# Moving PSUM tiles in natural batch order, with the sort by adapter done where the high and low parts of u are made

**Trace summary.** How to read it: one execution, slowest core, us unless ns; L and a number is a source line. 1 busy time by engine, 2 the same in 40 slices (tenths; PEclk the granted TensorE clock), 3 DMA queues, 4 the chain that set the end, 5 groups by cost and what they waited for, 6 DMA issues and landing times.

```text
span 74.8 us, 2150 instructions
## 1 busy us (share of the span) xinstructions
PE 69.2 (93%) x359; PEld 56.4 (75%) x359; DVE 39.9 (53%) x121; ACT 46.4 (62%) x124; POOL 27.4 (37%) x68
## 2 busy tenths in 40 slices
PE   5999999899989999999999999999999999999800
PEld 2229989799968888888888888888888888888500
DVE  3248859699888599915943213396495311300000
ACT  2954799968885995649851552993993263336320
POOL 6547878789405999991007300000000000000000
PEclk9999999999999999999999999999999999999996
DMA  0899999999999403446996444443344435333423
GB/s 0 190 291 401 391 397 355 365 372 412 405 399 405 195 11 96 109 114 146 248 380 208 116 109 111 111 101 96 86 105 105 109 91 125 89 90 111 140 61 88
DMA packets 7921, 14.46 MB, mean 193 GB/s; under 512 B 1664, under 2 KB 2240, under 8 KB 7904
## 3 DMA queue, kind: packets, MB, share of 16 engines
q1 hardware_dynamic: 7280, 12.78, 53.7%
q0 software_dynamic: 288, 1.05, 5.0%
q10 hardware_dynamic: 336, 0.46, 1.9%
HBM read 9.56 MB, written 4.72 MB: 191 GB/s over the span
## 4 chain that ended last, share of the span: by engine, by line
PE 79%; DVE 7%; DMA 3%; issue 3%; DVEq 2%; ACT 1%; ACTq 0%
PE z_ps L802 37%; PE u_ps L802 29%; PE u_ps L755 11%; DMA head_sb<-head 3%; DVE blocks L223 2%; DVEq L189 1%; ACT z_tile L467 1%; DVE u_raw L240 1%; PE rows_ps L755 1%; PE slots_ps L755 1%; DVEq L223 0%; DVE in_slot L612 0%; ACT u_hi L522 0%; DVE onehot L589 0%; DVE pos_row L581 0%
## 5 line engine op out<-in xcount | busy, mean ns | idle before, releaser
L645 DVE TENSOR_TENSOR u_lo<-u_raw,u_hi 128x512 fp32r<-128x512 f32 x17 | 12.2, 722 | 17.2 <-ACT u_hi L480 17.0
L360 POOL TENSOR_TENSOR w_raw<-w_raw,eye_sb 128x128 f32<-128x128 f32 x20 | 13.8, 718 | 9.7 <-DMA w_raw<-w 5.8
L802 PE MATMUL z_ps<-w_hi,u_hi 128*128 (+1 forms) x40 | 15.5, 392 | 0.3 <-ACT u_hi L522 0.3
L802 PE MATMUL z_ps<-w_lo,u_hi 128*128 (+1 forms) x40 | 15.4, 389 | 0.0
L755 PE MATMUL u_ps<-blocks,x_all 128*128 128x128 f32 x120 | 14.6, 278 | 0.3 <-issue 0.3
L755 PEld LDWEIGHTS u_ps<-blocks,x_all 128*128 128x128 f32 x120 | 13.8, 192 | 1.3 <-DMA x_all<-x 0.9
L480 ACT CAST u_hi<-u_raw 128x512 fp32r x19 | 11.8, 621 | 4.8 <-issue 4.7
L802 PE MATMUL u_ps<-w_lo,u_hi 128*128 x32 | 12.5, 389 | 0.0
L802 PE MATMUL u_ps<-w_hi,u_hi 128*128 x32 | 12.5, 389 | 0.0
L443 ACT COPY u_raw<-u_ps 128x128 f32 x48 | 9.3, 280 | 4.0 <-PE u_ps L755 3.4
L630 DVE TENSOR_TENSOR w_lo<-w_raw,w_hi x16 | 10.8, 737 | 1.5 <-ACT w_hi L458 1.5
(11 more groups left out here) (78 smaller groups left out, 47.2 us busy)
## 6 DMA issues: line engine op xcount, KB each, us to landing
out<-z_tile SPq DMA_DIRECT2D x66, 64.0 KB, 1.6
x_all<-x SPq DMA_DIRECT2D x14, 256.0 KB, 4.6
w_raw<-w SPq DMA_DIRECT2D x6, 512.0 KB, 6.8
w_raw<-w SPq DMA_DIRECT2D x4, 256.0 KB, 5.5
w_raw<-w POOLq DMA_DIRECT2D x2, 512.0 KB, 5.6
x_all<-x SPq DMA_DIRECT2D x4, 128.0 KB, 5.9
out<-z_tile ACTq DMA_DIRECT2D x6, 64.0 KB, 2.0
tab_sb<-tab ACTq DMA_DIRECT2D x1, 68.0 KB, 2.0
```

Of the source, the lines that this page charges most:

```text
L360: nc.gpsimd.tensor_tensor(at, at, ident, ALU.add).then_inc(eye_added, 1)
L645: v.tensor_tensor(by_chunk(u_lo[:, t % U_RING, :]), u_raw[:, :, bass.ds(start, P)], by_chunk(u_hi[:, t % U_RING, :].bitcast(F32)), ALU.sub ...
L802: return nc.tensor.matmul(z_bank(t)[:], u_part[:, u, c * P:(c + 1) * P], chunk_of(w_part, k, c), start=first, stop=last)
```

**Old kernel.**

- time, median of 3 runs: 76.96 us (76.88 to 77.09)
- time of the profiled execution: 77.13 us
- span in the profile: 74.8 us
- TensorE matmul busy (PE): 69.2 us, 93%
- ScalarE busy (ACT): 46.4 us, 62%
- VectorE busy (DVE): 39.9 us, 53%
- GpSimd busy (POOL): 27.4 us, 37%
- chain of waits, share of the span: PE 79%, DVE 7%, DMA 3%, issue 3%
- ACT u_raw<-u_ps, 128x128 pieces, L443: 48 instructions, 280 ns each
- ACT u_hi<-u_raw, 128x512, L480: 19 instructions, 621 ns each
- ACT z_tile<-u_ps, 128x512, L467: 8 instructions, 586 ns each
- DVE u_lo<-u_raw,u_hi, 128x512, L645: 17 instructions, 722 ns each
- PE u_ps<-blocks,x_all (mix), L755: 120 instructions, 278 ns each
- granted TensorE clock: 0.992 of full speed over the span

**Computes.**

```python
# x: (64, 32, 512); itok_B_3_7: adapter of each batch (values 3..7); itok_B_0_15: condition of each batch (0..15)
def reference(x, itok_B_3_7, itok_B_0_15, L0_cond_weight, L1_cond_weights):
    w = L0_cond_weight[itok_B_3_7]                 # (64, 512, 512)
    x = x + jnp.einsum('bsi,boi->bso', x, w)
    W = L1_cond_weights[itok_B_0_15]               # (64, 32, 32)
    x = x + jnp.einsum('bct,bcd->bdt', x, W)
    return x
```

**Modification.** Each natural tile leaves PSUM with one instruction into natural order. The meta table holds the four first columns of each sorted tile (an empty slot points at 32 zeroed columns), and `u_hi` and `u_lo` of a tile are made by four instructions each, every one from one batch's 32 columns of each chunk. The matmul and the copy for `pos_row` are gone, and the counting on VectorE comes after three of its blocks instead of before the first. Three natural tiles (13, 14, 15) are mixed in halves instead of two; the small table matmuls come after natural tiles 3 and 6 instead of 1 and 4; GpSimd makes one more of the first adapter's low chunks; products after the first wait for `w_lo` only behind their four u_hi x w_hi matmuls.

```diff
@@ -22,30 +22,30 @@
 MIN_TILES = BATCH // SLOTS
 MAX_TILES = (BATCH + ADAPTERS * (SLOTS - 1)) // SLOTS
 ALL_SLOTS = MAX_TILES * SLOTS
-U_COLS = ROWS + (SLOTS - 1) * CH
+U_COLS = ROWS + CH
 
 U_BANKS = 4
 W_RING = 4
 U_RING = 3
 Z_RING = 8
 Z_BANKS = 4
-WARM_UP, AFTER_POS = 7, 2
-
-
-
-PAIR = (NAT - 2, NAT - 1)
+WARM_UP = 9
+
+
+
+TRIO = (NAT - 3, NAT - 2, NAT - 1)
 
 
 TO_DVE = (10, 11)
-TO_ACT = tuple(n for n in range(PAIR[0]) if n not in TO_DVE)
+TO_ACT = tuple(n for n in range(TRIO[0]) if n not in TO_DVE)
 
 
 BY_BOTH = 2
-BY_POOL = (0, 1, 2, 4, 6, 8, 10, 12, 14, 15)
+BY_POOL = (0, 1, 2, 4, 6, 8, 9, 10, 12, 15)
 BY_DVE = tuple(range(BY_BOTH)) + tuple(n for n in range(NAT) if n not in BY_POOL)
 
 
-EYE_AFTER, COUNTS_AFTER, ROWS_AFTER = 3, 1, 4
+EYE_AFTER, COUNTS_AFTER, ROWS_AFTER = 3, 3, 6
 
 
 FIRST_AFTER = 13
@@ -53,7 +53,7 @@
 
 
 HI_AFTER = {9: 3}
-LO_BY_POOL, LO_BY_DVE = (0,), (1, 2, 3)
+LO_BY_POOL, LO_BY_DVE = (0, 2), (1, 3)
 
 
 H_ALL = 0
@@ -71,7 +71,8 @@
 T_END = T_W1 + CONDS * CH
 
 
-M_START, M_PLACE, M_NEXT, M_WIDTH = 0, 1, 2, 4
+
+M_COLS, M_NEXT, M_PLACE, M_WIDTH = 0, SLOTS, SLOTS + 1, SLOTS + 2
 
...
 
-        def pair_bank(i, h):
-
-            return ((slots_ps, rows_ps), (u_ps[PAIR[0] % U_BANKS], u_ps[PAIR[1] % U_BANKS]))[h][i]
-
-        def places(which, n):
-
-            return fours(which, pos_row, SLOTS * n, ROWS - CH)
-
-        def moved_half(copy, i, h, at):
+        def trio_bank(i, h):
+
+            return ((z_ps[1], slots_ps, rows_ps), [u_ps[n % U_BANKS] for n in TRIO])[h][i]
+
+        def moved_half(copy, i, h):
+
+            return copy(of_tile(TRIO[i])[:, halves(h)], by_chunk(trio_bank(i, h)[:])[:, halves(h)])
+
+        def of_tile(n):
+
+            return u_raw[:, :, n * P:(n + 1) * P]
+
+        def of_slot(parts, t, j, chunks):
+
+            return by_chunk(parts[:, t % U_RING, :])[:, chunks, j * CH:(j + 1) * CH]
+
+        def high_parts(t, at, chunks=slice(0, CHUNKS)):
 
             for j in range(SLOTS):
-                last = copy(u_raw[:, halves(h), bass.ds(at[j], CH)],
-                            by_chunk(pair_bank(i, h)[:])[:, halves(h), j * CH:(j + 1) * CH])
+                last = nc.scalar.copy(of_slot(u_hi, t, j, chunks), u_raw[:, chunks, bass.ds(at[j], CH)])
+            return last
+
+        def low_parts(t, at, chunks=slice(0, CHUNKS)):
+            for j in range(SLOTS):
+                last = nc.vector.tensor_tensor(of_slot(u_lo, t, j, chunks), u_raw[:, chunks, bass.ds(at[j], CH)],
+                                               of_slot(u_hi, t, j, chunks).bitcast(F32), ALU.subtract)
             return last
 
         def z_bank(t):
@@ -247,11 +254,10 @@
         def columns(h):
             return slice(h * STEPS // 2, (h + 1) * STEPS // 2)
 
-        def numbers(which, t, count=1):
-
-            row = fours(which, meta[:].rearrange("o t m -> o (t m)"), M_WIDTH * t, ROWS - CH, M_WIDTH * count)
-            return [(row[i], nc.s_assert_within(row[i + M_NEXT], 0, ADAPTERS - 1))
-                    for i in range(0, M_WIDTH * count, M_WIDTH)]
+        def numbers(which, t):
+
+            row = fours(which, meta[:].rearrange("o t m -> o (t m)"), M_WIDTH * t, ROWS, SLOTS + 1)
+            return row[:SLOTS], nc.s_assert_within(row[M_NEXT], 0, ADAPTERS - 1)
...
@@ -287,11 +293,11 @@
                              ).then_inc(chunk_landed[c], 16)
             load_chunk(0)
             load_chunk(1)
-            for n in range(FIRST_AFTER, PAIR[0]):
+            for n in range(FIRST_AFTER, TRIO[1]):
                 load_x(n)
             load_chunk(2)
             for h in range(2):
-                for i, n in enumerate(PAIR):
+                for i, n in enumerate(TRIO[1:]):
                     sp.dma_start(x_all[:, n, columns(h)], x[n * P:(n + 1) * P, columns(h)]
                                  ).then_inc(x_half_landed[h][i], 16)
             load_chunk(3)
...
         @prog.gpsimd
         def _(pool):
-            nc.gpsimd.memset(col_32[:], float(CH)).then_inc(col_set, 1)
             for q in range(4):
...
             eye_first(1)
             eye_first(2)
             lo_first(0)
+            lo_first(2)
             eye_first(3)
             pool.wait_ge(meta_ready, 1)
             n_used = total(pool, 1, 1, ADAPTERS)
...
 
             def out_of_psum(n):
-                if n == 0:
-                    act.wait_ge(pos_ready, 1)
-                at = places(ENG.Activation, n)
                 act.wait_ge(u_ready, n + 1)
-                for j in range(SLOTS):
-                    last = nc.scalar.copy(u_raw[:, :, bass.ds(at[j], CH)],
-                                          by_chunk(u_ps[n % U_BANKS][:])[:, :, j * CH:(j + 1) * CH])
-                last.then_inc(act_moved, 1)
+                nc.scalar.copy(of_tile(n), by_chunk(u_ps[n % U_BANKS][:])).then_inc(act_moved, 1)
...
-            def u_high(t, start):
+            def u_high(t, at):
 
                 if t >= U_RING:
                     act.wait_ge(z_ready, t - U_RING + 1)
-                nc.scalar.copy(by_chunk(u_hi[:, t % U_RING, :]), u_raw[:, :, bass.ds(start, P)]
-                               ).then_inc(u_hi_ready, 1)
-
-            def step(t, start, new):
+                high_parts(t, at).then_inc(u_hi_ready, 1)
+
+            def step(t, at, new):
 
                 if t + 2 < MAX_TILES:
-                    u_high(t + 2, start)
+                    u_high(t + 2, at)
                 if t + 3 < MAX_TILES:
                     hi_of(t + 3, new)
                 z_out(t)
-                return numbers(ENG.Activation, t + 3)[0] if t + 3 < MAX_TILES else (None, None)
...
             made = 0
             for n in TO_ACT:
-                if n == TO_ACT[-1]:
-                    at = places(ENG.Activation, PAIR[0])
                 out_of_psum(n)
                 if n == EYE_AFTER:
                     make_eye()
                 while made < HI_AFTER.get(n, 0):
                     hi_first(made)
                     made += 1
-
-
-            act.wait_ge(pair_ready, 1)
-            moved_half(nc.scalar.copy, 0, 0, at).then_inc(act_half_moved, 1)
+            act.wait_ge(meta_ready, 1)
+            at, new = numbers(ENG.Activation, 0)
+
+
+            for i in range(2):
+                act.wait_ge(trio_ready, i + 1)
+                moved_half(nc.scalar.copy, i, 0).then_inc(act_half_moved, 1)
             act.wait_ge(raw_end_zeroed, 1)
             act.wait_ge(dve_moved, len(TO_DVE))
             act.wait_ge(act_moved, len(TO_ACT))
-            act.wait_ge(act_half_moved, 1)
+            act.wait_ge(act_half_moved, 2)
             act.wait_ge(dve_half_moved, 1)
-            for c in range(CHUNKS // 2):
-                nc.scalar.copy(u_hi[:, 0, c * P:(c + 1) * P], u_raw[:, c, 0:P]).then_inc(u_hi_chunk, 1)
-            act.wait_ge(pair_ready, 3)
-            moved_half(nc.scalar.copy, 0, 1, at).then_inc(act_half_moved, 1)
+            high_parts(0, at, halves(0)).then_inc(u_hi_half, 1)
+            for i in (1, 2):
+                act.wait_ge(trio_ready, 4 + i)
+                moved_half(nc.scalar.copy, i, 1).then_inc(act_half_moved, 1)
+            act.wait_ge(act_half_moved, 4)
+            act.wait_ge(dve_half_moved, 2)
+            high_parts(0, at, halves(1)).then_inc(u_hi_rest, 1)
             hi_first(CHUNKS - 1)
-            act.wait_ge(meta_ready, 1)
-            (_, new), (start, following) = numbers(ENG.Activation, 0, 2)
-            act.wait_ge(act_half_moved, 2)
-            act.wait_ge(dve_half_moved, 2)
-            u_high(1, start)
+            at, following = numbers(ENG.Activation, 1)
+            u_high(1, at)
             hi_of(1, new)
             hi_of(2, following)
             n_tiles = total(act, 0, MIN_TILES, MAX_TILES)
-            (start, new), = numbers(ENG.Activation, 2)
+            at, new = numbers(ENG.Activation, 2)
             for t in range(MIN_TILES - 1):
-                start, new = step(t, start, new)
-            step_from(MIN_TILES - 1, start, new, out_rows(MIN_TILES - 1))
+                at, new = step(t, at, new)
...
-
             dve.wait_ge(head_landed, 16)
-            mark(v.tensor_scalar(key_own[:], head_i(H_ADAPTER), float(BATCH), head_f(H_ROW), ALU.mult, ALU.add))
-            keyed = mark(v.scalar_tensor_tensor(key_all[:], head_i(H_ALL, BATCH), float(BATCH), head_f(H_SLOT, BATCH),
-                                                ALU.mult, ALU.add))
-            v.tensor_reduce(lowest[:], head_i(H_ALL, BATCH, 1), AX.X, ALU.min).then_inc(lowest_ready, 1)
-            after(keyed)
-            v.scalar_tensor_tensor(before[:], key_all[:], key_own[:], ones([BATCH, BATCH]), ALU.is_gt, ALU.mult,
-                                   accum_out=n_later[:]).then_inc(before_ready, 1)
             cond = two_conds(0, ENG.DVE, 2)
             dve.wait_ge(blocks_zeroed, 4)
             dve.wait_ge(tab_landed, 16)
             slot(0, 2, cond[0])
             slot(0, 3, cond[1]).then_inc(dve_block, 1)
```

(179 more changed lines are left out.)

**After the run.** New time over old: 1.038, so slower.

The kernel after takes 80.03 us (79.31 to 80.42, 4 runs) against 77.03 us: ratio 1.038, 95% interval 1.030 to 1.046. It is about 3 us slower. A run that took over 1.5% more than the fastest of its kernel is left out of the ratios in this document, though not of the medians. The profiled execution took 79.31 us with a span of 77.3 us, 2.5 us longer than the span before. TensorE is busy 69.8 us (69.2 before), so most of what came is idle time. The mean granted clock is lower (0.976 of full speed, 0.992 before), but in both profiles it is 90% or more in every slice up to the last matmul and falls only in slices behind it, so the clock isn't the reason.

The account below looks back on a forecast made before the run. The prediction took TensorE to bound the kernel from 21.5 us to the end, so only an earlier start of the products could gain: 0.32 + 0.2 = about 0.5 us less, 76.4 us, range 75.9 to 77.1.

Parts of the forecast that it names:

- The products start earlier: Ahead of the first product matmul: an earlier mix and less idle TensorE together take about 0.5 us off.
- an earlier start of the mix: Before the mix at 5.30 us: without counting and pos matmul ahead, block 0 comes earlier, giving about 0.2 us.
- the idle time between mix and products: From 21.19 to 21.51 us: three half tiles run while u's first half is finished, removing nearly all 0.32 us.
- The waiting in product tile 0 stays at 0.39 us: Inside product tile 0: the 0.39 us wait stays, as four pieces for u_hi's second half and u_lo also come late.
- The steady stage of 2.72 us a tile leaves room: During the products: four pieces, about 0.8 us a tile on ScalarE and 0.9 on VectorE, fit within 2.72 us.
- The strongest way to end slower: At product tile 3, ScalarE's four weight casts delay u_hi; TensorE waits 0.3 to 0.5 us per adapter: 77.6 us; slower 0.14.

**Why the prediction was wrong.**

I had forecast 76.4 us, half a microsecond less than before, and the kernel took 80.03 us, three more. **The main cause is the load of a tile's numbers from the meta table into registers** (one row of the table for every product tile, read by ScalarE and again by VectorE). The change made it five numbers instead of four, and rows 24 bytes apart instead of 16; on ScalarE its median went from 312 to 742 ns, with 1.12 us and more for every odd tile, and on VectorE it took 587 to 1492 ns instead of 343 to 597. With these loads put alone into the kernel before, that kernel took 80.02 us (ratio 1.037, 1.033 to 1.041); with aligned loads of four numbers in the kernel after, which leave out the place of each tile's fourth batch, and the same instructions otherwise, it took 77.84 us instead of 80.03. Which of the two engines' loads costs more wasn't tried.

The steps of the prediction, one by one:

- **The products start earlier: right, but the term was too small.** I had 0.5 us, 0.2 from an earlier start of the mix and 0.32 from the idle time between mix and products. The trace shows 1.18 us: the mix began 0.49 us earlier (4.81 instead of 5.30 us), a pause of 0.26 us at 14.43 us is gone, the mix is 0.16 us shorter besides, and the idle time fell from 0.32 to 0.05 us. With the loads taken back to four numbers and the pieces to one instruction of 128 neighbouring columns (the sort left out), the kernel took 76.47 us (ratio 0.994, 0.990 to 0.997), with products that start at 20.88 us, 0.63 us earlier than before: so there is a gain, and in the kernel after it was paid away behind it.
- **The waiting in product tile 0 stays at 0.39 us: wrong.** The 0.39 was misread to begin with: it came from a chain of waits whose first piece runs to the end of its last matmul, 0.17 us past the start of tile 2 (27.34 against 27.17 us), and by its start times tile 0 lost 0.22 us before. After, tiles 0 to 4 lose 2.06 us by their start times; 0.93 of it is in tile 0, which takes 3.65 us to the start of tile 1, and 0.71 in tile 3. TensorE waits for `u_hi` of tile 1, which stands behind a load of 1.13 us on ScalarE, and for the low part of the second adapter's weights, which is made by engines that have both fallen behind: with the long loads alone in the kernel before, VectorE began on it at 28.76 instead of 26.17 us, and TensorE waited 1.6 us.
- **"The steady stage of 2.72 us a tile leaves room": this is the step that failed.** I set busy times against the 2.72 us that TensorE takes for a tile: 0.8 us for four pieces on ScalarE instead of 0.62, and about 0.9 instead of 0.72 on VectorE. The work of a step is also its register loads, its address instructions (four a tile instead of one, with a median of 37 ns on ScalarE and 46 on VectorE) and the stores that it issues, none of which counts as busy. I priced the loads at nothing and never looked at their size or layout, though the diff shows both. The middle of the products, from tile 5 on, has room indeed: two tiles take 5.44 us in both kernels. The start, where four casts for the new adapter come in between, and the end, where ScalarE also issues stores, have none: from its last result copy but one to its last, ScalarE took 2.72 us before, which is the period of TensorE, and 3.43 us after (70.02 to 73.45 us), with a load of 1.12 us in it.
- **The end of the kernel was missing from the sum.** In the last steps ScalarE loads two table rows (the tile's numbers and its output rows), makes `u_hi` of a tile that doesn't exist, copies a result and issues two stores of about 0.36 us each. Before, that fitted between two results, and the last copy started 0.03 us after the last matmul; after, it starts 1.94 us after it, of which about 0.8 us hangs on one store issue of 1.16 us in that trace, from a cause that stays open. In the kernel before with the long loads alone the last copy started 0.63 us late (73.51, 74.14), with the four pieces alone 0.54 us. Copying ahead of `u_hi` in these steps alone gave 79.67 us, no clear gain, since the store then came behind `u_hi` and a load. That fits the length of a whole step on ScalarE mattering there, and not the place of the copy in it; a kernel with the stores moved ahead too wasn't tried.
- **The strongest way to end slower was named at the right tile, but too small and for the smaller reason.** I had it as ScalarE bringing `u_hi` of product tile 3 late because of the pieces, 77.6 us. Tile 3 does wait, but for the low part of the weights, and with `u_hi` and `u_lo` in four pieces and nothing else changed the kernel before took 78.45 us (ratio 1.018, 1.012 to 1.024). The pieces thus cost about 1.4 us, and the kernel after with short loads loses the same by them: 77.84 us with four pieces, 76.47 with one instruction.

The account: loads alone +3.1 us, pieces alone +1.4, earlier products -1.2, together 3.3, where 3.0 was measured. The effects add roughly; the third term comes from a single trace, that of the fastest run. Within the kernel after, shortening the loads gave back 2.2 us and then one instruction instead of four 1.4 us, but the traces of those two kernels began their products about 0.6 us later than that of the kernel after, once behind a wait of 0.6 us for x and once behind matmuls that were further apart at the start of the mix. Why they did stays open.

The load's own two changes are told apart as far as this: with rows 32 bytes apart, so that every row starts alike, five numbers took 532 to 752 ns and the ratio fell from 1.038 to 1.016 (1.007 to 1.024, from two runs); with four numbers starting 16-byte aligned they took 304 to 512 ns (median 311), and the ratio was 1.010 (1.005 to 1.015). So both the alignment of odd rows and the fifth number make the load longer. In the kernel's time the part of the alignment rests on those two runs, and that of the fifth number isn't shown, since the intervals of 1.016 and 1.010 overlap. This takes it that the table itself starts on a 16-byte boundary; the addresses weren't read.

**What to carry to other kernels.**

Before adding a value to a row that an engine loads into registers for every tile, look up that load's duration in the trace, keep the row at four numbers that start 16-byte aligned where you can (0.31 us here on ScalarE, against 0.53 us and more aligned and 1.12 and more unaligned for five), and count it in the engine's step: busy shares leave it out. Compare the full step of an off-path engine, with its loads, address instructions and store issues, to the period of the engine that bounds the kernel, separately at the start, at changes of weights and at the end. Here a gain ahead of the bound stage was lost because the helpers didn't keep up with the earlier start.

**What the runs showed of the hardware.**

A load of registers from SBUF is neither one fixed cost nor one cost per number: four aligned numbers took 0.31 us on ScalarE and 0.34 to 0.35 on VectorE by the median, five from a 16-byte boundary 0.53 to 0.75 on ScalarE, and five from a row that starts 8 bytes past one 1.12 us and more. Three more loads of the kernel before fit a price by aligned groups of four rather than by numbers (ScalarE's of the number of tiles, one number, ScalarE's of the first two table rows, eight aligned numbers, and VectorE's of two condition numbers that start 8 bytes past a multiple of 16 of their table; the one ahead of it took 0.78 us):

```profile
L195 ACTq TENSOR_LOAD <-totals x1: 282/282/282, 23.0 to 23.0; - x1
L189 ACTq TENSOR_LOAD <-meta x1: 544/544/544, 21.7 to 21.7; - x1
L189 DVEq TENSOR_LOAD <-head_sb x1: 539/539/539, 5.0 to 5.0; - x1
```

One number cost nearly as much as four aligned ones, eight aligned no more than five, and two unaligned ones more than four aligned. That is a reading of a few loads, not a rule that was tested.

The Trainium skill, DMA: Bandwidth & Descriptors, section Latency and other measured facts, gives about 600 ns as the floor of a `tensor_load`; the 0.31 us measured here lie below it, so for small aligned loads from SBUF the measurement decides. The Trainium skill, Runtime: NRT & Kernel Launch, section Instruction fetch mechanics, gives about 200 ns a register for loads of registers from HBM; 1.12 us for five unaligned numbers from SBUF comes near that (224 ns each), the aligned ones don't (78 ns each for four).

One cast of 128x512 from SBUF took 0.62 us on ScalarE and four of 128x128 together 0.90 us; a step with four pieces is longer than these 0.28 us by its three further address instructions as well, and in the kernel before the cut of `u_hi` on ScalarE, together with the same cut of `u_lo` on VectorE, cost 1.4 us. Which of the two costs more wasn't tried.
